# Attention and expert kernel: 512-column weighted sums, eight equal groups of blocks, the last group's jobs in three buffer sets

**Profiler page.** How to read it: one execution, slowest core, us unless ns; L and a number is a source line. 1 busy time by engine, 2 the same in 40 slices (tenths; PEclk the granted TensorE clock), 3 DMA queues, 4 the chain that set the end, 5 groups by cost and what they waited for, 6 DMA issues and landing times.

```text
span 5922.4 us, 126567 instructions
## 1 busy us (share of the span) xinstructions
PE 5316.7 (90%) x48170; PEld 2560.7 (43%) x48170; DVE 5088.9 (86%) x10213; ACT 4317.6 (73%) x3491; POOL 2003.2 (34%) x3972
## 2 busy tenths in 40 slices
PE   3899999998999989998999999999899999999854
PEld 1333334453344434543344434444345444445543
DVE  3999998898988899989988999888999899999500
ACT  2888887787877777877877778777778777778511
POOL 1232332234522244223532345223543234434411
PEclk7999999999999999999999999999999999999877
DMA  4343224432444424243343413444243344443444
GB/s 114 85 109 70 31 44 90 93 90 55 81 105 93 85 52 97 87 90 71 76 96 87 98 53 73 109 89 90 49 94 90 86 105 108 100 104 105 138 147 130
DMA packets 526544, 528.53 MB, mean 89 GB/s; under 512 B 39792, under 2 KB 431728, under 8 KB 525936
## 3 DMA queue, kind: packets, MB, share of 16 engines
q1 hardware_dynamic: 513648, 486.87, 36.3%
q0 software_dynamic: 12288, 33.57, 1.7%
HBM read 390.65 MB, written 129.65 MB: 88 GB/s over the span
## 4 chain that ended last, share of the span: by engine, by line
PE 58%; DVE 19%; issue 10%; DMA 7%; SPq 5%; POOL 0%; ACT 0%; POOLq 0%; DVEq 0%; ACTq 0%
PE R L591 22%; PE S L580 20%; DVE E L715 17%; DMA xs<-sorted_dram 5%; PE M L554 5%; PE M L544 4%; PE M L505 3%; SPq L370 3%; DMA k_dram<-kparts 1%; PE S L554 1%; PE M L490 1%; PE M L514 1%; SPq L420 0%; SPq L419 0%; SPq L426 0%
## 5 line engine op out<-in xcount | busy, mean ns | idle before, releaser
L715 DVE TENSOR_SCALAR_CACHE_REDUCE E<-S 128x1024 f32<-128x1024 f32 x4096 | 4846.3, 1218 | 444.6 <-PE S L580 414.2
L640 ACT ACTIVATE E<-E,row_min 128x4096 f32<-128x4096 f32 x1024 | 3803.0, 3715 | 598.6 <-DVE row_min L722 598.2
L580 PE MATMUL S<-qT,kT 128*128 128x512 bf16 x8192 | 2398.3, 385 | 218.8 <-DVE E L715 175.4
L591 PE MATMUL R<-E,wsum 128*32 128x256 f32 x32768 | 2211.1, 389 | 0.0
L897 POOL TENSOR_TENSOR rz<-zsum,minus_one 128x1 f32<-128x1 f32 x1024 | 564.4, 551 | 3206.9 <-ACT E L640 3205.0
L591 PEld LDWEIGHTS R<-E,wsum 128*32 128x32 f32 x32768 | 864.6, 110 | 1233.0 <-issue 771.5
L580 PEld LDWEIGHTS S<-qT,kT 128*128 128x128 bf16 x8192 | 592.0, 98 | 1474.9 <-DVE E L715 723.9
L658 ACT ACTIVATE hid<-M,bias_s 128x128 f32<-128x128 f32 x724 | 206.3, 368 | 359.4 <-PE M L544 359.4
L544 PEld LDWEIGHTS M<-xT,w1s 128*128 128x128 f32 x2896 | 381.4, 193 | 51.2 <-issue 0.7
L554 PE MATMUL M<-w2s,hid 128*128 128x256 f32 x1448 | 380.4, 387 | 4.1 <-DMA w2s<-in_L_ffn_W 4.1
L544 PE MATMUL M<-xT,w1s 128*128 128x128 f32 x2896 | 382.5, 276 | 0.0
(11 more groups left out here) (179 smaller groups left out, 2599.9 us busy)
## 6 DMA issues: line engine op xcount, KB each, us to landing
w1s<-in_L_ffn_W SPq DMA_DIRECT2D x205, 512.0 KB, 3.9
w2s<-in_L_ffn_W SPq DMA_DIRECT2D x205, 512.0 KB
sorted_dram<-hid SPq DMA_DIRECT2D x12, 2816.0 KB, 18.3
qT<-q_dram SPq DMA_DIRECT2D x256, 128.0 KB, 9.4
kT<-k_dram SPq DMA_DIRECT2D x256, 128.0 KB, 10.2
bias_s<-bias_dram SPq DMA_DIRECT2D x205, 130.0 KB, 2.7
xs<-sorted_dram SPq DMA_DIRECT2D x205, 128.0 KB, 3.2
sorted_dram<-ysb SPq DMA_DIRECT2D x205, 128.0 KB
```

Source lines behind the costliest of these rows:

```text
L580: last = pe.matmul(S[n % 3][:, h, :], kT[b % 2][:, tile_cols(tile)], qT[b % 2][:, q0:q0 + 512], start=True, stop=True)
L591: last = pe.matmul(R[32 * q:32 * q + 32, h, :], wsum[T % 3][:, DH * (1 - e):DH * (3 - e)], E[T % RING][:, a0:a0 + ROWS], start=(tile == 0 ...
L640: nc.scalar.activation(E[T % RING][:, :], E[T % RING][:, :], ACT.Exp, bias=row_min[T % 3][:, :], scale=-1.0, accum_out=zsum[T % 3][:, :]). ...
L715: dve.tensor_scalar(E[T % RING][:, ch * CHUNK:(ch + 1) * CHUNK].rearrange("p (h n) -> p h n", h=2), S[n % 3][:, :, :], -1.0, None, ALU.mul ...
```

**Starting point.**

| | before |
|---|---|
| median of 3 runs | 5929.33 us |
| profiled execution, its span | 5924.37 us, 5922.4 us |
| TensorE, VectorE, ScalarE, GpSimd busy | 5316.7, 5088.9, 4317.6, 2003.2 us |
| granted TensorE clock, 100 to 5550 us | 0.98 |
| the same, 5750 to 5850 us | 0.78 |
| DMA share and rate, 5750 to 5850 us | 0.48, 149 GB/s |
| TensorE busy, 5750 to 5850 us | 54.56 us |
| job outputs taken by VectorE from 5548 us on | 33 |
| chain that ended last | PE 58%, DVE 19%, issue 10%, DMA 7%, SPq 5% |

**Computes.**

```python
mod = (silu(c) @ wmod).reshape(2, 6, 1, -1)          # x: (2, 4096, 256) float32
sa, ca, ga, sb, cb, gb = mod[:, 0], ..., mod[:, 5]   # ga, gb kept away from 0
h = layernorm(x) * (1 + ca) + sa
Q, K, V = h @ Wq + bq, h @ Wk + bk, h @ Wv + bv      # reshaped to (2, 16, 4096, 16)
A = softmax(einsum('neax,nebx->neab', Q * s, K * s), axis=2)   # over the queries a
x = x + ga * (einsum('neab,neax->neax', A, V).reshape(2, 4096, 256) @ Wo + bo)
h = layernorm(x) * (1 + cb) + sb
top 2 of 8 experts by h @ Wg + bg, weights by softmax of the two
eo[e] = relu(h @ W1[e] + b1[e]) @ W2[e] + b2[e]      # 256 -> 512 -> 256
x = x + gb * (gamma * normalised(mixed + h) + beta)
```

**Patch.** The weighted sum takes the same quarter of both halves of the tile's exponentials in one matmul of 512 columns, instead of two of 256. The 32 blocks form eight groups of four, instead of eleven groups that get smaller towards the end. The jobs of the last group are placed after attention, use three buffer sets in turn that lie in the memory of the exponentials, and are ordered so that a job's `U` comes ahead of the previous job's `Y`. The last four blocks have buffers of their own; they are mixed and normalised on VectorE, with GpSimd for the gathers and the inverse deviation. The expert and row numbers are read from the table once for each job.

```diff
-GROUP_SIZES = (4, 4, 4, 4, 4, 4, 3, 2, 1, 1, 1)
+GROUP_SIZES = (4,) * 8
+TAIL_SETS = 3
 ...
+    tile = NT + TABLE_READY + 2
+    order = [("xT", jobs[0]), ("xT", jobs[1]), ("U", jobs[0])]
+    for j in jobs:
+        order += [("U", j + 1)] * (j + 1 in jobs) + [("xT", j + 2)] * (j + 2 in jobs) + [("Y", j)]
 ...
+def job_set(j):
+    return (0, j) if j < TAIL_JOB else (1 + (j - TAIL_JOB) % TAIL_SETS, (j - TAIL_JOB) // TAIL_SETS)
+def job_before(j):
+    n = j - 1 if j < TAIL_JOB else j - TAIL_SETS
+    return n if n >= 0 and job_set(n)[0] == job_set(j)[0] else None
 ...
-    for b in range(BLOCKS):
-        done = JOB_AT["Y", FIRST_JOB[GROUP_OF[b] + 1] - 1] + 3
-        free = max(done, free)
+    for b in range(FIRST_BLOCK[NG - 1]):
+        g = GROUP_OF[b]
+        free = max(free, JOB_AT["Y", FIRST_JOB[g + 1] - 1] + 3, NT + TABLE_READY + 3 if g == NG - 2 else 0)
 ...
+        w1s = [sb("w1s", [P, 2, FF])[:, :, :]] + [tail_part(n, 0, (2, FF)) for n in range(TAIL_SETS)]
+        w2s = [sb("w2s", [P, NF, D])[:, :, :]] + [tail_part(n, 1024, (NF, D)) for n in range(TAIL_SETS)]
 ...
             def load_up(j):
+                if j == TAIL_JOB:
+                    sp.wait_ge(r_tile_done, NT)
+                row = row_reg[j] = sp.value_load(job_entry(j, 1), min_val=0, max_val=BUFS * BUF_ROWS - P)
+                e = expert_reg[j] = sp.value_load(job_entry(j, 0), min_val=0, max_val=NE - 1)
+                if prev is not None:
+                    wait_piece(sp, "xT", prev)
+                sp.dma_start(xs[k], sorted_dram[bass.ds(row, P), :]).then_inc(xs_in[k], 16)
+                if prev is not None:
+                    wait_piece(sp, "U", prev)
+                sp.dma_start(w1s[k], W1[bass.ds(e, 1), :, :].rearrange("e (k p) f -> p (e k) f", p=P)).then_inc(w1_in[k], 16)
 ...
-                h, e = unit // 2, unit % 2
+                heads = E[T % RING][:, :].rearrange("p (h q e r) -> p q e h r", h=2, q=4, e=2)
                 for q in range(4):
-                    a0 = ((4 * h + q) * 2 + e) * ROWS
-                    last = pe.matmul(R[32 * q:32 * q + 32, h, :], wsum[T % 3][:, DH * (1 - e):DH * (3 - e)], E[T % RING][:, a0:a0 + ROWS],
-                                     start=(tile == 0 and unit == 0), stop=(tile == TILES - 1 and unit == 3), skip_group_check=True)
+                    last = pe.matmul(R[32 * q:32 * q + 32, :, :], wsum[T % 3][:, DH * (1 - e):DH * (3 - e)], heads[:, q, e, :, :],
+                                     start=(tile == 0 and e == 0), stop=(tile == TILES - 1 and e == 1), skip_group_check=True)
 ...
+            def mix_last(n):
+                for t in range(2):
+                    dve.scalar_tensor_tensor(rows[:, t, :], first[:, t, :], gate[:, b, 0, t:t + 1], rows[:, t, :], ALU.mult, ALU.add).then_inc(last_link, 1)
+                ...
+            def normalise_last(n):
+                ...
+            def gather_last(n):
+                if n == 0:
+                    for k, count in enumerate(stores_to(NJ - 1)):
+                        pool.wait_ge(y_stored[k], 16 * count)
+                for k in range(2):
+                    for t in range(2):
+                        pool.indirect_dma_start(last_parts[n][k][:, t, :], None, sorted_dram,
+                                                bass.IndirectOffsetOnAxis(ap=row_of[:, b, t, k:k + 1], axis=0)).then_inc(last_gathered[n], 16)
+            def deviation_last(n):
+                ...
```

More of the change, by code:

```diff
@@ L76, in take_tile @@
         return t
-    for g in range(NG):
+    for g in range(NG - 1):
         jobs = range(FIRST_JOB[g], FIRST_JOB[g + 1])
@@ L85, in job_tiles @@
                 tile += 1
+    jobs = range(FIRST_JOB[NG - 1], FIRST_JOB[NG])
+    assert tile <= NT
+    tile = NT + TABLE_READY + 2
+    order = [("xT", jobs[0]), ("xT", jobs[1]), ("U", jobs[0])]
+    for j in jobs:
+        order += [("U", j + 1)] * (j + 1 in jobs) + [("xT", j + 2)] * (j + 2 in jobs) + [("Y", j)]
+    for kind, n in order:
+        at[kind, n] = tile
+        tile += 1
     return at
@@ L90, with stores_to @@
 NJ = FIRST_JOB[NG]
+TAIL_JOB = FIRST_JOB[NG - 1]
+def job_set(j):
[3 more added lines that the diff above has]
+    return n if n >= 0 and job_set(n)[0] == job_set(j)[0] else None
+def stores_to(j):
+    return [sum(job_set(n)[0] == k for n in range(j + 1)) for k in range(1 + TAIL_SETS)]
 def piece_tables():
@@ L168, in adaln_layer, with tail_part, bias_of @@
         h2 = sb("h2", [P, 2, D])
[L171 to L177, removed]
+        def tail_part(n, first, shape):
+            return E[n][:, first:first + shape[0] * shape[1]].rearrange("p (a b) -> p a b", a=shape[0])
+        w1s = [sb("w1s", [P, 2, FF])[:, :, :]] + [tail_part(n, 0, (2, FF)) for n in range(TAIL_SETS)]
+        w2s = [sb("w2s", [P, NF, D])[:, :, :]] + [tail_part(n, 1024, (NF, D)) for n in range(TAIL_SETS)]
+        xs = [sb("xs", [P, D])[:, :]] + [E[n][:, 2048:2048 + D] for n in range(TAIL_SETS)]
+        xT = [sb("xT", [P, 2, P])[:, :, :]] + [tail_part(n, 2304, (2, P)) for n in range(TAIL_SETS)]
+        hid = [sb("hid", [P, NF, P])[:, :, :]] + [tail_part(n, 2560, (NF, P)) for n in range(TAIL_SETS)]
+        ysb = [sb("ysb", [P, D])[:, :]] + [E[n][:, 3072:3072 + D] for n in range(TAIL_SETS)]
+        bias_s = [sb(f"bias_s{n}", [P, NF + D])[:, :] for n in range(2)] + [E[n][:, 3328:3328 + NF + D] for n in range(TAIL_SETS)]
+        def bias_of(j):
+            k, turn = job_set(j)
+            return (j % 2, j // 2) if k == 0 else (1 + k, turn)
         yg = sb("yg", [P, 2, D])
@@ L182, in adaln_layer @@
         x1k = sb("x1k", [P, 2, D])
+        last_parts = [[tail_part(RING - 2 + n // 2, 2048 * (n % 2) + 512 * k, (2, D)) for k in range(4)] for n in range(GROUP_SIZES[NG - 1])]
         wq_s, wk_s, wv_s = (sb(n, [P, 2, D]) for n in ("wq_s", "wk_s", "wv_s"))
@@ L200, in adaln_layer @@
               for n in ("one", "two", "out")}
+        last_st, last_mv, last_ve, last_rs, last_nm = (
+            [sb(f"last_{n}{k}", [P, 2, w] if w else [P, 2]) for k in range(GROUP_SIZES[NG - 1])]
+            for n, w in (("st", 6), ("mv", 2), ("ve", 0), ("rs", 0), ("nm", 0)))
         mhalf = sb("mhalf", [P, 2])
@@ L262, in adaln_layer @@
         x_in, x1_in = sem("x_in"), sem("x1_in")
-        xs_in, w1_in, w2_in, bias_in, y_stored = sem("xs_in"), sem("w1_in"), sem("w2_in"), [sem("bias_in0"), sem("bias_in1")], sem("y_stored")
+        xs_in, w1_in, w2_in, y_stored = ([sem(f"{n}{k}") for k in range(1 + TAIL_SETS)] for n in ("xs_in", "w1_in", "w2_in", "y_stored"))
+        bias_in = [sem(f"bias_in{k}") for k in range(2 + TAIL_SETS)]
+        last_kept_in = [sem(f"last_kept_in{n}") for n in range(GROUP_SIZES[NG - 1])]
+        last_gathered = [sem(f"last_gathered{n}") for n in range(GROUP_SIZES[NG - 1])]
+        last_link, last_mixed, last_centred, last_normed = sem("last_link"), sem("last_mixed"), sem("last_centred"), sem("last_normed")
         q_parts_out, k_parts_out, qk_in = sem("q_parts_out"), sem("k_parts_out"), sem("qk_in")
@@ L275, in adaln_layer @@
         bn_done, mean_ready, var_eps, rstd_ready, shift_ready, centred, scaled, normed = (
-            {n: sem(f"{s}_{n}") for n in ("one", "two", "out")}
+            {n: sem(f"{s}_{n}") for n in ("one", "two", "out", "last")}
             for s in ("bn_done", "mean_ready", "var_eps", "rstd_ready", "shift_ready", "centred", "scaled", "normed"))
@@ L396, in job_entry @@
                 return table[0:1, g % TAB_RING, what, n:n + 1]
+            row_reg, expert_reg = {}, {}
             def load_up(j):
                 g = JOB_GROUP[j]
+                k, _ = job_set(j)
+                prev = job_before(j)
                 if j == FIRST_JOB[g]:
@@ L410, in load_up @@
+                if k == 0 and j > 1:
                     wait_taken(sp, "Y", j - 2)
[L411 to L414, removed]
+                elif k and prev is not None:
+                    wait_taken(sp, "Y", prev)
@@ L416, in load_down @@
+                sp.dma_start(bias_s[bias_of(j)[0]], bias_dram[bass.ds(e, 1), :, :].rearrange("e p n -> p (e n)")).then_inc(bias_in[bias_of(j)[0]], 16)
             def load_down(j):
[L417 to L420, removed]
+                k, _ = job_set(j)
@@ L422, in store_y @@
+                prev = job_before(j)
+                if prev is not None:
+                    wait_piece(sp, "Y", prev)
+                sp.dma_start(w2s[k], W2[bass.ds(expert_reg[j], 1), :, :].rearrange("e (f p) n -> p (e f) n", p=P)).then_inc(w2_in[k], 16)
             def store_y(j):
+                k, _ = job_set(j)
                 wait_taken(sp, "Y", j)
-                row = sp.value_load(job_entry(j, 1), min_val=0, max_val=BUFS * BUF_ROWS - P)
-                sp.dma_start(sorted_dram[bass.ds(row, P), :], ysb[:, :]).then_inc(y_stored, 16)
+                sp.dma_start(sorted_dram[bass.ds(row_reg[j], P), :], ysb[k]).then_inc(y_stored[k], 16)
@@ L428, in _, with load_last_kept @@
+            def load_last_kept():
```

(142 more changed lines are left out.)

12 lines of the change are left out of this document (3 added, 9 removed).

**Effect.** Change in run time: -2.4%.

The changed kernel takes 5789.5 us (median of four runs, 5786.29 to 5790.72), against 5928.98 us before in runs of the same chip. The ratio is 0.9763, with a 95% interval of 0.9746 to 0.9779: faster by 139 us, where 279 were forecast.

A forecast was written before the change was run, and what follows sets the result against it. TensorE and VectorE were taken to share the bound during attention, with job matmuls and loads after it; 5929 - 110 (wider weighted sum) - 15 (fewer jobs in attention) - 150 (after attention) = 5654 us, predicted as 5650, range 5510 to 5760.

The forecast's parts named there:

- half of the weighted sum's overhead of 0.23 us a round would go with half the passes: Attention's heavy tiles: eight 512-column passes instead of sixteen save 0.23 us a tile, 110 us in all (40 to 220).
- TensorE paces the heavy tiles: Attention: with a heavy piece TensorE runs without a gap, 5.66 us a tile, in about 470 of 1024 tiles.
- VectorE's wait of 414 us is the most a faster TensorE can return: Attention: VectorE waits 414 us in all for scores, the upper limit of what a faster TensorE gives back.
- The 5.0 us for VectorE's tile: Attention: VectorE needs four score copies of 1.22 us, about 5.0 us a tile with its small work.
- Fewer jobs in attention, 15 us: Attention: eleven fewer jobs fall into it, saving about 15 us.
- After attention, 150 us: Work after attention: some 370 us fall to 220 us, 150 less.
- Routing was put at 50 us: After attention, ahead of the jobs: some 50 us of routing for the last block.
- the end at 30: After attention, behind the jobs: about 30 us of gathers and normalisation.
- the 23 jobs at 6 us, 138 us: After attention: 23 jobs remain, with three buffer sets, at 6 us a job, 138 us.
- lower bound of 5.5 us of TensorE work a job: Jobs after attention: 6 us reckoned between TensorE's busy 5.5 us per job and the DMA's share of half.
- The feared way to slower, strips running two at a time over strided columns,: Attention: a round's weighted sum takes 1.7 us instead of 1.0, kernel about 6900 us; slower in all 0.04.

**Why the forecast was wrong on attention and nearly right behind it.**

The kernel became 139 us faster, where 279 were forecast. **Nearly all of the gain lies behind attention:** that stretch fell from 370.7 to 248.5 us, by the traces because 23 jobs are done there instead of 33 and one comes every 7.1 us instead of 10.64. Attention itself ended only 13 us earlier, where 125 were forecast, and the larger part of the miss is one step.

**The step that failed: that half of the weighted sum's overhead of 0.23 us a round would go with half the passes.** This was forecast as 0.23 us in each of 470 heavy tiles (those with a half of a projection or of a job's matmuls between the scores), 110 us in all. The overhead is real, but it does not belong to the passes. With the 256-column sum alone put back the changed kernel takes 5792.65 us instead of 5789.5, no difference within the intervals, and from weighted sum to scores a round takes 1.00 us with eight passes and 1.01 with sixteen. The weight loads that fell away (864.6 to 327.5 us busy) had been hidden under the streaming.

**Main cause of the miss: a round of the weighted sum costs its columns plus about 0.24 us for turning the array from whole to strips and back, and the change altered neither.** A round is one chunk's scores and what TensorE does behind them; the weighted sum runs in four column strips of 32 outputs, the pieces of other work on the whole array. From the start of scores to that of the weighted sum takes 0.52 us, where to a whole-array piece it takes 0.44; from the weighted sum to the next scores takes 1.00, where 0.86 is streaming. The pieces alternate bfloat16 scores with float32 matmuls too, and show no such cost. With half the columns left out the step to the next scores took 0.58 us and the 0.24 stayed. With both halves of a tile in one round the second half added 0.86 us, and a heavy tile fell from 5.65 to 5.41 us. At these turns the trace shows weight load and matmul beginning together, while between whole-array matmuls the load begins 0.22 us ahead. In the Trainium skill, TensorEngine Tiling (Array Packing), section Key Properties, it is stated that a change of the tiling mode, not of the tile alone, drains TensorE. The trace agrees: the cost goes with the turns. How the 0.24 us divides between the drain and the unhidden load was not separated.

**TensorE paces the heavy tiles: right, but not each returns what TensorE gains.** With half of the weighted sum's columns left out the kernel took 5567.12 us, 222 less, nearly all of it in heavy tiles. With one round a tile TensorE had 0.24 us less to do, and the tiles with a job's first matmul step became 0.23 us shorter, those with its second only 0.11; the kernel took 5764.04 us, 25 less. That run also moved work within a tile, and the tiles with the output projection lost 26 us by it; but a saving for TensorE times 470 tiles was too much as well.

**That VectorE's wait of 414 us is the most a faster TensorE can return: not refuted, but too wide a bound.** The run with half the columns returned 222 us, and in it the tiles with the projection of V ran as short as a light tile, 4.64 us; VectorE still waited 277.8 us for scores. In the changed kernel TensorE waits 173 us for late rows of a job, and VectorE with it; TensorE waited 158.6 us for them between 200 and 5300 us of the kernel before, and the forecast passed this over. The 5.0 us for VectorE's tile was wrong too: it is 4.64 us where VectorE is the limit, because the copy of the next chunk begins together with the read-out of the last one's minimum, 1.14 us after the last one began; counting busy means of 1.22 us four times over adds up overlapped time.

**Fewer jobs in attention, 15 us: about 5 by the traces.** With the 256-column sum put back attention ended at 5546.7 us, against 5551.7 in the kernel before; the other 8 us of the 13 go with the wider sum or lie in the scatter of single executions. That the 13 came near the 15 is luck.

**After attention, 150 us: 122 measured.** Routing was put at 50 us and took 39; the end at 30 and took 36. The term that was mis-sized is the 23 jobs at 6 us, 138 us: they took 173; the shorter routing hid a part of that. Its lower bound of 5.5 us of TensorE work a job was low already: 54.56 us busy in 100 us, with a job every 10.70, is 5.8. The first output came only 16 us after the first load, where the sum had 6 for a job, with the DMA engines 0.95 busy at 325 GB/s on three sets of weights and the rows of four blocks at once. After it a job came every 7.1 us, since TensorE's order puts a transposition ahead of the matmul that frees the way to the next: matmul, store, load and transposition form a loop of 6.7 us. With the transposition one step later a job came every 6.4 us and the stretch after attention lasted 232.4 us instead of 248.5, by the traces; the times of the two kernels (5777.13 and 5789.5 us) have intervals that overlap. What the three sets, the order of the steps and TensorE's clock (0.91 granted while the jobs ran, 0.77 before) each gave was not tried apart.

**The feared way to slower, strips running two at a time over strided columns,** did not happen: eight passes of 512 columns stream in 0.86 us, the time of four whole-array passes of 256.

**What to carry to other kernels.**

Before halving the number of passes, ask whether the overhead beside the streaming goes with passes or with the rounds between two forms of use; a place in the trace where two rounds already stand together answers that without a run. The kernel before had one in each block:

```profile
2974.80 1.93 PE L591 MATMUL R<-E,wsum 128*32 128x256 f32 x32
2976.67 0.60 PE L580 MATMUL S<-qT,kT 128*128 128x512 bf16 x2
```

The sixteen passes more added 0.86 us to the 1.01 of a single round, the bare streaming. Second, bound a gain by splitting the waiting engine's idle time by its length and its last cause, not by its sum. Third, when sets of buffers are added, follow the order on each engine once around: a transposition placed one step early tied three sets to one loop.

**What the runs showed of the hardware that was not expected.**

Strips of 32 outputs side by side, in float32, stream at the full fourfold rate: 0.86 us for half of a tile's exponentials, which is what a whole-array piece of four passes of 256 columns takes. The kernel before shows it for passes of 256 columns, the kernel with one round a tile for passes of 512, which read two stretches of 256 columns that lie apart. Turning from the whole array to strips and back costs about 0.24 us a round here. Successive score copies on VectorE stand closer than one lasts; in the timeline of the kernel after:

```profile
3153.27 1.22 DVE L793 TENSOR_SCALAR_CACHE_REDUCE E<-S 128x1024 f32<-128x1024 f32 x1
3154.41 0.09 DVE L793 DVE_READ_ACCUMULATOR E<-S 128x1 f32 x1
3154.41 1.22 DVE L793 TENSOR_SCALAR_CACHE_REDUCE E<-S 128x1024 f32<-128x1024 f32 x1
```

They begin 1.14 us apart and last 1.22 us each; the second begins together with the read-out of the first one's minimum.
